# Last batch's routing weights spread on TensorE by 32-row matmuls with a 0/1 matrix, with new step orders for every engine

## Chip, core, metric

One core of a Trainium2 chip runs the whole program. The metric is the device time of one execution in microseconds; the kernel before takes 196.96 us, the median of 3 runs (196.68 to 197.00).

## What is computed

The input x is (8, 16, 16, 128) in fp32: 8 batches of 256 tokens with 128 channels. Three blocks follow one another.

```
# block 1, self-attention of each batch, D = 16
f, g, h = x @ Wf + bf, x @ Wg + bg, x @ Wh + bh
t = gamma * softmax(f g^T) h @ Wv + bv + x
# block 2, on y = layernorm(t)
c = cos(y by head + theta); p = cumprod(c); p[0] = prod(c[1:])     # 8 heads of 16
x1 = layernorm(y + attention(p, p, p) @ W_comb^T + b_comb)
q = cos(x1[:, :8]) * cos(phi); t = t + layernorm(x1 + relu(q @ W1^T + b1) @ W2^T + b2)
# block 3, on u = layernorm(t): 32 experts of 32 hidden units, the best 2 per token
sel = sigmoid(u @ expert_sel^T); w = sel where it is among the top 2, else 0
h[t, e, :] = relu(u[t] @ keys[e]); out = t + sum_e w[t, e] * h[t, e, :] @ values[e]
```

## The kernel before

All 8 batches stay in SBUF; a batch is two tiles of 128 tokens (`TB` = 2) or, transposed, 128 channels by N = 256 tokens. The program is written engine by engine, with a named step per batch for each part of the work: `conv_*` is block 1, `proj_*`, `attn_*` and `ffn_*` are block 2, `norm_second` and `norm_third` are its last normalization and the statistics for block 3, `moe_*` is block 3. A step name exists on several engines: `moe_pair` on TensorE is the matmuls, on VectorE what reads their result. The table `ORDER` gives, for each engine, the place of every step in that engine's program; `run_steps` sorts by place and writes the steps out in that sequence. Engines run their own sequence in order and wait for each other by semaphores only, so `ORDER` sets how batches interleave.

Block 3 of a batch goes like this. `moe_transpose` turns T1 into XTT, `moe_select` computes the router's scores; on VectorE `moe_select` and `moe_topk` make W, 128 tokens by 32 weights for each of the two tiles, with zeros but for two experts per token. Now each weight has to multiply the 32 hidden units of its expert. `moe_spread` on TensorE transposes W into a PSUM bank, ScalarE copies it to WT (32 partitions x 256), SyncE (SP) writes WT to a DRAM buffer (L468), and `moe_rows` reads it back with four DMAs (L475), each of which spreads rows over 32 partitions. The result, WB, holds for each of 8 chunks (EB) of 4 experts (EPB) a 128 x 256 tile of weights. `moe_pair` q (0 to 3) multiplies two chunks of keys by XTT into the single bank `hidden_ps[0]` (L725); VectorE takes max(., 0) times WB in one operation (L1119) and writes HWT; TensorE multiplies HWT by the values and accumulates over the 8 chunks in `moe_ps` (L708). The output group of pair q - 1 is issued inside `moe_pair` q, behind the keys of pair q; that of pair 3 is `moe_output`. The next keys must wait until VectorE has read the bank. At the end VectorE adds XTT (`moe_output`, L1127), and SP stores.

`warm` steps issue one idle-data matmul of 512 columns each by `keep_clock` (L493), into `ffn_ps` early and into `hidden_ps[1]` late; they compute nothing. There are 54, and six more at the very start. `sin_table` on ScalarE (L788) runs a one-column Silu, ahead of cosine steps, which loads the table of functions that also serves Sin and Tanh; Exp stands in another table, which serves Tanh too. The compiler puts a table load before an activation whose function isn't in the table at hand. GpSimd does the splits into bf16 parts (`conv_project`, `ffn_cos`), the reciprocal square roots (`proj_norm`, `norm_second`, `norm_third`), sums such as XR (`conv_scores`, L1196) and T0B, and once `prep_w1`.

The end of TensorE's sequence, with the number of the batch behind the point and W for warm steps:

```
... ffn_output.6 moe_spread.5 moe_pair3.4 W*3 moe_transpose.6 W moe_select.6 W*2 ffn_transpose.7
moe_output.4 ffn_hidden0.7 moe_spread.6 ffn_hidden1.7 moe_pair0.5 ffn_output.7 moe_pair1.5
moe_pair2.5 W*2 moe_transpose.7 W moe_select.7 moe_pair3.5 moe_output.5 moe_pair0.6 moe_spread.7
W moe_pair1.6 moe_pair2.6 moe_pair3.6 moe_output.6 moe_pair0.7 W*7 moe_pair1.7 moe_pair2.7
moe_pair3.7 moe_output.7
```

## Time and profile before

| | |
|---|---|
| time, median of 3 runs | 196.96 us (196.68 to 197.00) |
| span of the profiled execution, first to last instruction | 194.7 us |
| what lies around the span in the median | 2.3 us |
| TensorE / VectorE / ScalarE / GpSimd busy | 180.4 / 128.0 / 109.9 / 91.9 us |
| keys matmuls L725, output matmuls L708 | 34.2 us, 33.3 us |
| idle-data matmuls L493 | 18.5 us |
| granted TensorE clock | 1.00 throughout |
| DMA traffic | 14.08 MB |

The profile is one execution. Busy time of TensorE (PE) counts filler like any other matmul, and the ends of matmuls are modelled, so a group of pipelined matmuls shows some tenths more than the distance to the next one. The chain of waits follows the last instruction back to what released it, step by step; its entries don't overlap, so durations along it can be added. A timeline row is a group of instructions, with the idle time of the engine before it and what ended that in brackets.

### The profile page before, as it was taken

What the parts mean: (1) busy time and instruction counts of PE and PEld (TensorE: products, weight loads), DVE (VectorE), ACT (ScalarE), POOL (GpSimd) and SP (SyncE); (2) the same over time, 40 slices, a digit from 0 to 9 for tenths busy, and PEclk for the clock granted to TensorE, in tenths of its full rate; (3) what the DMA queues carried; (4) which work ended last, traced back from release to release, by engine and by line L of the source; (5) the groups of instructions that cost most, each with busy time, mean ns of one, the idle gap of its engine ahead of it and who ended that gap; (6) DMA issues with size and microseconds to landing.
All of it is one profiled execution on the core that took longest, in us unless ns stands there. A gap on an engine that the chain in (4) does not pass through costs nothing.

```text
span 194.7 us, 4211 instructions
## 1 busy us (share of the span) xinstructions
PE 180.4 (93%) x1402; PEld 127.0 (65%) x1402; DVE 128.0 (66%) x451; ACT 109.9 (56%) x224; POOL 91.9 (47%) x237
## 2 busy tenths in 40 slices
PE   7989789998989999999999999999999969999994
PEld 3556455656665768776776677858867937677672
DVE  0267878576886789688965879686385764763332
ACT  2146798986997884777288798736925223010000
POOL 4665686855386265855651563452442450110000
PEclk9999999999999999999999999999999999999999
DMA  6990000000002600053001440720190074803800
GB/s 153 335 350 6 3 2 2 3 2 3 0 0 79 146 2 0 3 141 84 2 2 37 127 91 10 169 47 3 61 215 32 4 178 103 189 0 96 185 2 27
DMA packets 7174, 14.08 MB, mean 72 GB/s; under 512 B 1120, under 2 KB 5616, under 8 KB 6128
## 3 DMA queue, kind: packets, MB, share of 16 engines
q1 hardware_dynamic: 6848, 13.65, 27.1%
q8 instruction: 11, 0.18, 0.4%
q10 hardware_dynamic: 304, 0.16, 0.3%
q14 instruction: 11, 0.09, 0.2%
HBM read 12.49 MB, written 1.31 MB: 71 GB/s over the span
## 4 chain that ended last, share of the span: by engine, by line
PE 48%; POOL 17%; DVE 15%; ACT 7%; issue 7%; DMA 4%; SPq 1%; POOLq 0%; DVEq 0%; ACTq 0%
PE hidden_ps L725 9%; PE moe_ps L708 8%; PE attn_ps L625 5%; PE sc_ps L611 4%; PE ffn_ps L676 4%; POOL rstd L1171 4%; DMA WB<-w_dram 3%; PE conv_ps L580 2%; PE hidden_ps L493 2%; PE attn_ps L633 1%; POOL YB L1230 1%; PE attn_ps L648 1%; POOL var L1169 1%; DVE HWT L1119 1%; ACT L788 1%
## 5 line engine op out<-in xcount | busy, mean ns | idle before, releaser
L725 PE MATMUL hidden_ps<-XTT,keys_sb 128*128 128x256 f32 x128 | 34.2, 389 | 0.7 <-DVE HWT L1119 0.7
L708 PE MATMUL moe_ps<-HWT,val_sb 128*128 128x256 f32 x128 | 33.3, 384 | 0.0
L1119 DVE SCALAR_TENSOR_TENSOR HWT<-hidden_ps,WB 128x512 f32<-128x512 f32 x32 | 21.9, 685 | 16.1 <-PE hidden_ps L725 13.7
L808 ACT ACTIVATE EB_<-sc_ps 128x1024 f32<-128x1024 f32 x28 | 28.7, 1026 | 5.6 <-PE sc_ps L611 5.4
L708 PEld LDWEIGHTS moe_ps<-HWT,val_sb 128*128 128x128 f32 x128 | 23.7, 190 | 4.7 <-DVE HWT L1119 1.0
L725 PEld LDWEIGHTS hidden_ps<-XTT,keys_sb 128*128 128x128 f32 x128 | 22.1, 190 | 5.5 <-DVE HWT L1119 3.0
L1169 POOL TENSOR_SCALAR var<-mv 128x2 f32<-128x2 f32 x24 | 5.4, 226 | 31.4 <-DVE mv L894 30.5
L611 PE MATMUL sc_ps<-HLT 32*128 32x256 f16 x224 | 17.1, 270 | 1.2 <-ACT EB_ L808 0.7
L1171 POOL TENSOR_TENSOR rstd<-var,minushalf 128x2 f32<-128x2 f32 x24 | 16.8, 700 | 2.0
L625 PE MATMUL attn_ps<-EB_,PA 128*32 128x256 f32 x256 | 16.5, 384 | 0.0
L676 PE MATMUL ffn_ps<-w2T_sb,HID 128*128 128x128 f32 x128 | 16.1, 279 | 0.0
L676 PEld LDWEIGHTS ffn_ps<-w2T_sb,HID 128*128 128x128 f32 x128 | 15.1, 192 | 1.2 <-issue 0.9
L611 PEld LDWEIGHTS sc_ps<-HLT 32*128 32x128 f16 x224 | 8.8, 92 | 8.8 <-issue 4.9
L493 PE MATMUL hidden_ps<-idle_sb 128*128 128x512 bf16 x35 | 11.0, 422 | 1.7 <-DVE idle_sb L885 1.2
L828 ACT ACTIVATE HID<-ffn_ps 128x512 f32<-128x512 f32 x16 | 9.6, 598 | 5.2 <-PE ffn_ps L667 5.1
L788 ACT ACT_TABLE_LOAD x9 | 11.5, 1283 | 0.2
L625 PEld LDWEIGHTS attn_ps<-EB_,PA 128*32 128x32 f32 x256 | 7.0, 109 | 5.6 <-issue 1.6
L834 ACT COPY XTT<-ffn_ps 128x256 f32<-128x256 f32 x8 | 3.0, 369 | 13.1 <-PE ffn_ps L683 13.1
L1260 POOL TENSOR_TENSOR X1B<-X,b_b 128x256 f32<-128x256 f32 x8 | 5.8, 726 | 9.2 <-DVE X L1051 9.2
L1248 POOL COPY LH<-HL 128x256 uint32<-128x256 uint32 x8 | 3.2, 400 | 12.9 <-DVE HL L1023 12.9
L808 ACT ACT_TABLE_LOAD x7 | 9.0, 1283 | 0.1
L890 DVE BATCH_NORM_STATS2 st<-T 128x6 f32<-128x128 f32 x32 | 7.7, 281 | 0.1
(178 smaller groups left out, 367.7 us busy)
## 6 DMA issues: line engine op xcount, KB each, us to landing
WB<-w_dram SPq DMA_DIRECT2D x32, 256.0 KB, 4.5
XT<-in_xT SPq DMA_DIRECT2D x8, 128.0 KB, 5.0
out<-OB SPq DMA_DIRECT2D x8, 128.0 KB, 1.9
X<-in_x SPq DMA_DIRECT2D x7, 128.0 KB, 5.0
keys_raw<-in_keys SPq DMA_DIRECT2D x1, 512.0 KB, 5.8
val_sb<-in_values SPq DMA_DIRECT2D x1, 512.0 KB, 6.6
pb_sb<-in_pb SPq DMA_DIRECT2D x1, 464.0 KB, 5.0
w2T_sb<-in_w2T SPq DMA_DIRECT2D x1, 256.0 KB, 4.9
```

The costliest lines, as they stand in the source:

```text
L493: mm(bank[:, :], idle_sb[:, 0:P], idle_sb[:, :], start=True, stop=True)
L611: last = mm(score_bank(b, p)[:, (2 * i + t) * N:(2 * i + t + 1) * N], HLT[j, 0, h // 4, t * P:(t + 1) * P], HLT[j, side, h // 4, :], start ...
L625: last = mm(attn_ps[32 * j:32 * j + 32, g * N:(g + 1) * N], PA[:, b % 2, t, h, :], EB_[:, h, t, :], start=(t == 0), stop=(t == TB - 1))
L676: last = mm(ffn_ps[:, t * C:(t + 1) * C], HID[:, k, t * P:(t + 1) * P], w2T_sb[:, k, :], start=(k == 0), stop=(k == FB - 1))
L708: last = mm(moe_ps[:, 0:N], val_sb[:, k, :], HWT[:, k % 4, :], start=(k == 0), stop=(k == EB - 1), skip_group_check=True)
L725: last = mm(hidden_ps[0][:, i * N:(i + 1) * N], keys_sb[:, k * EPB:(k + 1) * EPB, :].rearrange("p e h -> p (e h)"), XTT[:, b % 4, :], star ...
L788: fn(turned[:, i:i + 1], minushalf[:, 0:1], ACT.Silu)
L808: fn(EB_[:, 2 * p:2 * p + 2, :, :].rearrange("p h t n -> p (h t n)"), score_bank(b, p)[:, :], ACT.Exp, scale=1.0 / math.sqrt(DK)).then_inc ...
L828: fn(HID[:, 2 * half:2 * half + 2, :].rearrange("p k n -> p (k n)"), ffn_ps[:, :], ACT.Relu).then_inc(s_hid, 1)
L890: last = V.bn_stats(st[:, which, b, t, :], src[:, t, :])
L1119: V.scalar_tensor_tensor(out=HWT[:, half, :].rearrange("p i n -> p (i n)"), in0=hidden_ps[0][:, :], scalar=0.0, in1=WB[:, b % 2, 2 * q:2 * ...
L1171: G.tensor_tensor(rstd[:, which, b, :], var[:, which, b, :], minushalf[:, :], ALU.pow).then_inc(rs, 1)
```

## The change

For the last batch (7) the weights no longer go through DRAM. `moe_topk` writes W four times side by side (W4, 128 tokens x 4 x 32, two operations). `last_turn` transposes it, which puts the 32 x 256 transposed weights on each of the four groups of 32 partitions (WT4). `onehot` is a 0/1 matrix, built by ScalarE from the identity in eight copies (`last_onehot`). `last_spread` on TensorE is eight matmuls with 32 rows of `onehot` as weights and 32 rows of WT4 as data: group q of partitions serves pair q, into one bank each (`last_bank`: banks that batch 7 no longer needs). `last_keys` writes the keys' products to `hidden_ps[0]`, ScalarE applies ReLU and stores to WB, VectorE multiplies the bank of spread weights by that (`last_spread` on VectorE), and `last_out` is the output group. Batches 0 to 6 are computed as before.

`ORDER` is new for all engines. There are 57 warm steps: 8 instead of 3 ahead of `conv_stack` 0, 7 instead of 17 from the last attention step of batch 7 on. The end of TensorE's sequence is now

```
... moe_pair0.4 attn_back.7 ffn_transpose.6 moe_output.3 ffn_hidden0.6 moe_spread.5 attn_combine.7
ffn_hidden1.6 moe_pair1.4 ffn_output.6 moe_pair2.4 moe_pair3.4 W moe_transpose.6 W*2 moe_select.6
moe_output.4 ffn_transpose.7 moe_pair0.5 ffn_hidden0.7 W moe_spread.6 ffn_hidden1.7 moe_pair1.5
ffn_output.7 moe_pair2.5 moe_pair3.5 W*2 moe_transpose.7 W moe_pair0.6 moe_output.5 moe_select.7
moe_pair1.6 moe_pair2.6 moe_pair3.6 last_turn last_keys.0 last_spread last_keys.1 moe_output.6
last_keys.2 last_out.0 last_keys.3 last_out.1 last_out.2 last_out.3
```

VectorE runs `moe_select` and `moe_topk` of batch 5 before `moe_pair0` of batch 4 instead of behind `moe_pair1`. ScalarE's `last_onehot` stands between `moe_spread` 4 and `attn_pair3` 7. GpSimd's `prep_w1` stands behind XR of batches 0 to 3 and ahead of `proj_norm` 0. On SP, stores 2 to 4 come before `moe_spread` 6.

```diff
     "tensor": {
...
-        "moe_pair0": (93, 142, 180, 197, 219, 244, 255, 262),
-        "moe_spread": (101, 131, 166, 187, 210, 229, 242, 256),
-        "moe_pair1": (121, 151, 183, 202, 225, 246, 258, 270),
-        "moe_pair2": (126, 154, 189, 208, 227, 247, 259, 271),
-        "moe_pair3": (130, 157, 191, 213, 230, 253, 260, 272),
-        "moe_output": (136, 172, 196, 216, 240, 254, 261, 273),
+        "moe_pair0": (110, 155, 190, 207, 232, 251, 264),
+        "moe_spread": (118, 145, 175, 199, 223, 237, 254),
+        "moe_pair1": (135, 161, 195, 215, 240, 256, 267),
+        "moe_pair2": (138, 163, 202, 221, 242, 258, 268),
+        "moe_pair3": (143, 169, 204, 228, 243, 259, 269),
+        "moe_output": (152, 186, 210, 235, 249, 265, 274),
+        "last_keys": (271, 273, 275, 277),
+        "last_turn": (270,),
+        "last_spread": (272,),
+        "last_out": (276, 278, 279, 280),
...
     "scalar": {
...
-        "sin_table": (9, 15, 34, 51, 71, 91, 117, 127, 145),
-        "proj_cos": (10, 18, 36, 52, 72, 92, 98, 128),
-        "ffn_cos": (35, 53, 74, 94, 118, 131, 146, 155),
+        "sin_table": (1, 15, 34, 43, 72, 73, 118, 147, 161),
+        "proj_cos": (10, 18, 36, 51, 76, 92, 98, 127),
+        "ffn_cos": (35, 53, 74, 96, 117, 130, 145, 156),
+        "last_keys": (167, 168, 169, 170),
+        "last_onehot": (143,),
+        "last_turn": (166,),
...
     "vector": {
...
-        "moe_select": (54, 76, 108, 127, 147, 162, 171, 181),
-        "moe_topk": (57, 82, 113, 129, 148, 163, 172, 182),
+        "moe_select": (58, 81, 108, 127, 146, 158, 171, 184),
+        "moe_topk": (59, 83, 109, 128, 148, 159, 172, 186),
+        "last_spread": (188, 190, 191, 192),
...
     "gpsimd": {
...
-        "prep_w1": (12,),
-        "proj_split": (9, 13, 22, 29, 37, 47, 50, 59),
+        "prep_w1": (8,),
+        "proj_split": (11, 15, 24, 30, 38, 47, 51, 59),
...
     "sync": {
...
-        "moe_spread": (0, 2, 4, 7, 9, 14, 16, 19),
-        "moe_rows": (1, 3, 6, 8, 12, 15, 18, 20),
-        "store": (5, 10, 11, 13, 17, 21, 22, 23),
+        "moe_spread": (0, 2, 4, 7, 10, 12, 17),
+        "moe_rows": (1, 3, 6, 8, 11, 13, 18),
+        "store": (5, 9, 14, 15, 16, 19, 20, 21),
...
         s_wT = sem("s_wT")
         s_keys_ps = sem("s_keys_ps")
         s_hw = sem("s_hw")
+        s_relu = sem("s_relu")
+        s_wide_ps = sem("s_wide_ps")
+        s_onehot = sem("s_onehot")
         s_out_ps = sem("s_out_ps")
         s_out_sb = sem("s_out_sb")
         x_in = [sem(f"x_in{b}") for b in range(NB)]
...
         SR = sb("SR", [P, NB, TB, E + 6])
         W = sb("W", [P, NB, TB, E])
         WT = sb("WT", [E, 2, N])
+        W4 = sb("W4", [P, TB, P // E, E])
+        WT4 = sb("WT4", [P, N])
+        onehot = sb("onehot", [P, 2, P])
         WB = sb("WB", [P, 2, EB, N])
         HWT = sb("HWT", [P, 4, N])
         OB = sb("OB", [P, 2, N])
...
         def exps_before(b, p):
             n = H // 2 * b + p
             return next((m + 1 for m in range(n - 1, -1, -1) if spare(m // 4, m % 4) == spare(b, p)), 0)
+
+        def last_bank(q):
+            return (conv_ps[:, :], both_ps[:, 0:2 * N], both_ps[:, 2 * N:4 * N], attn_ps[:, :])[q]
         def b16(bank, dt=BF16):
             return bank[:, :].bitcast(dt)
...
                     last = tr(hidden_ps[1][0:E, t * P:(t + 1) * P], W[:, b, t, :], ident[:, :])
                 last.then_inc(s_wT_ps, 1)
+            def last_keys(q):
+                if q == 0:
+                    pe.wait_ge(s_xtT, NB)
+                    pe.wait_ge(s_hw, EB // 2 * (NB - 1))
+                else:
+                    pe.wait_ge(s_relu, q)
+                for i in range(2):
+                    k = 2 * q + i
+                    last = mm(hidden_ps[0][:, i * N:(i + 1) * N], keys_sb[:, k * EPB:(k + 1) * EPB, :].rearrange("p e h -> p (e h)"),
+                              XTT[:, (NB - 1) % 4, :], start=True, stop=True)
+                last.then_inc(s_keys_ps, 1)
+
+            def last_turn(b):
+                pe.wait_ge(s_w, NB)
+                pe.wait_ge(s_wT, NB - 1)
+                pe.wait_ge(s_prob, H // 2 * NB)
+                for t in range(TB):
+                    last = tr(hidden_ps[1][:, t * P:(t + 1) * P], W4[:, t].rearrange("p r e -> p (r e)"), ident[:, :])
+                last.then_inc(s_wT_ps, 1)
+
+            def last_spread(b):
+                pe.wait_ge(s_onehot, 4)
+                pe.wait_ge(s_wT, NB)
+                pe.wait_ge(s_t0, NB)
+                pe.wait_ge(s_z, NB)
+                for i in range(2):
+                    for q in range(4):
+                        rows = slice(32 * q, 32 * q + 32)
+                        last = mm(last_bank(q)[:, i * N:(i + 1) * N], onehot[rows, i], WT4[rows, :], start=True, stop=True)
+                last.then_inc(s_wide_ps, 1)
+
+            def last_out(q):
+                moe_out(NB - 1, q)
+
             def moe_out(b, q):
-
+                if q == 0 and b:
+                    pe.wait_ge(s_out_sb, b)
                 pe.wait_ge(s_hw, EB // 2 * b + q + 1)
                 for i in range(2):
                     k = 2 * q + i
...
                 last.then_inc(s_keys_ps, 1)
                 if q:
                     moe_out(b, q - 1)
-                elif b:
-                    pe.wait_ge(s_out_sb, b)
             def moe_output(b):
                 moe_out(b, 3)
...
                 "ffn_transpose": ffn_transpose, "ffn_hidden": ffn_hidden, "ffn_output": ffn_output,
                 "moe_transpose": moe_transpose, "moe_select": moe_select, "moe_spread": moe_spread,
                 "moe_pair": moe_pair, "moe_output": moe_output,
+                "last_keys": last_keys, "last_turn": last_turn, "last_spread": last_spread, "last_out": last_out,
             })
 
...
                     act.wait_ge(s_hid_ps, 2 * b)
                 copy(QT[:, :], b16(ffn_ps)[0:QK, 0:N]).then_inc(s_qT, 1)
+            def last_keys(q):
+                act.wait_ge(s_keys_ps, EB // 2 * (NB - 1) + q + 1)
+                if q == 0:
+                    act.wait_ge(s_hw, EB // 2 * (NB - 2))
+                fn(WB[:, (NB - 1) % 2, 2 * q:2 * q + 2, :].rearrange("p i n -> p (i n)"), hidden_ps[0][:, :], ACT.Relu).then_inc(s_relu, 1)
+
+            def last_onehot(b):
+                act.wait_ge(s_ident, 6)
+                for q in range(4):
+                    rows = slice(32 * q, 32 * q + 32)
+                    for i in range(2):
+                        at = 32 * q + 2 * q + i
+                        last = copy(onehot[rows, i].rearrange("p (e h) -> p e h", e=EPB),
+                                    ident[rows, at:at + EB * (EPB - 1) + 1:EB][:, :, None].to_broadcast([32, EPB, HE]))
+                    last.then_inc(s_onehot, 1)
+
+            def last_turn(b):
+                act.wait_ge(s_wT_ps, NB)
+                copy(WT4[:, :], hidden_ps[1][:, 0:N]).then_inc(s_wT, 1)
+
             def moe_spread(b):
                 act.wait_ge(s_wT_ps, b + 1)
                 if b >= 2:
...
             run_steps("scalar", {
                 "sin_table": sin_table,
-                "moe_spread": moe_spread,
+                "moe_spread": moe_spread, "last_keys": last_keys, "last_turn": last_turn, "last_onehot": last_onehot,
                 "ffn_transpose": ffn_transpose,
                 "ffn_norm": ffn_norm,
                 "conv_turn": conv_turn,
...
                     last = V.match_replace(SR[:, b, t, :], R8[:, b, t, :], SG[:, b, t, :], 0.0)
                 last.then_inc(s_rest, 1)
                 dve.wait_ge(s_rest, b + 1)
-                V.scalar_tensor_tensor(out=W[:, b], in0=SR[:, b, :, 0:E], scalar=0.0, in1=SG[:, b, :, 0:E],
-                                       op0=ALU.is_equal, op1=ALU.mult).then_inc(s_w, 1)
+                if b < NB - 1:
+                    V.scalar_tensor_tensor(out=W[:, b], in0=SR[:, b, :, 0:E], scalar=0.0, in1=SG[:, b, :, 0:E],
+                                           op0=ALU.is_equal, op1=ALU.mult).then_inc(s_w, 1)
+                else:
+                    four = [P, P // E, E]
+                    for t in range(TB):
+                        last = V.scalar_tensor_tensor(out=W4[:, t], in0=SR[:, b, t, None, 0:E].to_broadcast(four), scalar=0.0,
+                                                      in1=SG[:, b, t, None, 0:E].to_broadcast(four),
+                                                      op0=ALU.is_equal, op1=ALU.mult)
+                    last.then_inc(s_w, 1)
             def moe_pair(b, q):
                 n = EB // 2 * b + q
...
                                        in1=WB[:, b % 2, 2 * q:2 * q + 2, :].rearrange("p i n -> p (i n)"),
                                        op0=ALU.max, op1=ALU.mult).then_inc(s_hw, 1)
+            def last_spread(q):
+                half = slice(2 * (q % 2), 2 * (q % 2) + 2)
+                dve.wait_ge(s_relu, q + 1)
+                dve.wait_ge(s_wide_ps, 1)
+                dve.wait_ge(s_out_ps, EB // 2 * (NB - 1) + q - 1)
+                V.tensor_tensor(HWT[:, half, :].rearrange("p i n -> p (i n)"), last_bank(q),
+                                WB[:, (NB - 1) % 2, 2 * q:2 * q + 2, :].rearrange("p i n -> p (i n)"), ALU.mult).then_inc(s_hw, 1)
+
             def moe_output(b):
                 dve.wait_ge(s_out_ps, EB // 2 * (b + 1))
                 if b >= 2:
...
                 "attn_transpose": attn_transpose, "attn_turn": attn_turn, "attn_combine": attn_combine,
                 "ffn_norm": ffn_norm, "ffn_angle": ffn_angle, "ffn_output": ffn_output,
                 "norm_second": norm_second, "norm_third": norm_third, "moe_select": moe_select, "moe_topk": moe_topk,
-                "moe_pair": moe_pair, "moe_output": moe_output,
+                "moe_pair": moe_pair, "moe_output": moe_output, "last_spread": last_spread,
             })
 
```

## Rows read from the trace of the kernel before

**Rows 1.** The page's busy times, instructions and shares of the span by engine:

```profile
PE 180.4 (93%) x1402; PEld 127.0 (65%) x1402; DVE 128.0 (66%) x451; ACT 109.9 (56%) x224; POOL 91.9 (47%) x237
```

**Rows 2.** Table by stretch: busy us of each engine, clock, DMA share, GB/s:

```profile
60.00:150.00 90.00, 87.37 (x771) 65.91 (x768) 66.58 (x236) 61.84 (x130) 46.00 (x110) 1.00 0.28 68
150.00:174.28 24.28, 22.06 (x123) 16.55 (x122) 15.98 (x70) 4.77 (x13) 7.65 (x17) 1.00 0.41 95
174.28:194.70 20.42, 17.02 (x73) 11.76 (x71) 6.72 (x12) 0.36 (x1) 0.00 (x0) 1.00 0.30 74
```

**Rows 3.** The same table for L493 alone: PE busy, then weight loads:

```profile
150.00:174.28 24.28, 2.76 (x9) 0.89 (x9) 1.00 0.41 95
174.28:194.70 20.42, 2.05 (x8) 0.78 (x8) 1.00 0.30 74
```

**Rows 4.** Chain of waits at the end: start us, us, what:

```profile
175.50 2.33 DMA w_dram<-WT
...
179.11 5.27 DMA WB<-w_dram
...
190.17 1.93 PE moe_ps L708 x8
```

**Rows 5.** Timeline, around the wait: start, us, instructions, idle before:

```profile
183.30 1.67 PE L493 MATMUL hidden_ps<-idle_sb 128*128 128x512 bf16 x7
...
185.21 1.13 PE L725 MATMUL hidden_ps<-XTT,keys_sb 128*128 128x256 f32 x4 [0.24 <-DVE HWT L1119]
...
187.12 1.13 PE L725 MATMUL hidden_ps<-XTT,keys_sb 128*128 128x256 f32 x4
```

**Rows 6.** Chain of waits, groups whose durations serve as prices:

```profile
137.86 0.54 PE sc_ps L611 x8
138.41 1.98 PE ffn_ps L676 x16
...
142.12 1.86 PE attn_ps L625 x32
...
173.93 0.86 PE hidden_ps L725 x4
```

**Rows 7.** PE's timeline, the hole before batch 6's last transpose:

```profile
155.98 0.81 PE L493 MATMUL hidden_ps<-idle_sb 128*128 128x512 bf16 x3
157.74 0.44 PE L683 MATMUL ffn_ps<-ident,T 128*128 128x128 f32 x2 [0.95 <-DVE T L913]
```

**Rows 8.** Groups by line: busy us, mean ns, then idle before by releaser:

```profile
L1119 DVE SCALAR_TENSOR_TENSOR HWT<-hidden_ps,WB 128x512 f32<-128x512 f32 x32 | 21.9, 685 | 16.1 <-PE hidden_ps L725 13.7 <-DMA WB<-w_dram 2.2
...
L788 ACT ACT_TABLE_LOAD x9 | 11.5, 1283 | 0.2
...
L828 ACT ACTIVATE HID<-ffn_ps 128x512 f32<-128x512 f32 x16 | 9.6, 598 | 5.2 <-PE ffn_ps L667 5.1
L808 ACT ACT_TABLE_LOAD x7 | 9.0, 1283 | 0.1
```

**Rows 9.** Timeline of the first 20 us, PE ahead of conv_stack 0:

```profile
7.44 1.49 PE L493 MATMUL ffn_ps<-idle_sb 128*128 128x512 bf16 x3
...
9.18 0.38 PE L555 MATMUL conv_ps<-identb,FGp 128*128 128x128 bf16 x4 [0.25 <-issue]
```

**Rows 10.** GpSimd's timeline, first and last instruction around prep_w1:

```profile
26.99 0.24 POOL L1176 TENSOR_TENSOR w_c<-pa_sb,phi_t 128x32 f32<-128x32 f32 x1
...
29.72 0.62 POOL L1240 TENSOR_TENSOR PA<-SC,CS 128x240 f32<-128x240 f32 x1
```

**Rows 11.** ACT's timeline, two table loads and the Exp behind each:

```profile
78.29 1.28 ACT L808 ACT_TABLE_LOAD   x1
80.80 1.02 ACT L808 ACTIVATE EB_<-sc_ps 128x1024 f32<-128x1024 f32 x1 [1.23 <-PE sc_ps L611]
...
115.03 1.28 ACT L808 ACT_TABLE_LOAD   x1
116.33 1.02 ACT L808 ACTIVATE EB_<-sc_ps 128x1024 f32<-128x1024 f32 x1
```

128 lines of the change are left out of this document (64 added, 64 removed), and 30 rows, old and new, of the table ORDER.

## The prediction

> **What bounds the kernel now.** I read the shares of the span first: TensorE (PE) is busy 93% of a span of 194.7 us and no other engine comes near it [rows 1]. A busy PE is not a useful PE here: part of it is idle-data filler from the helper `keep_clock` (L493). So I next took the table by stretches twice, once for everything and once for L493 alone [rows 2, 3]. From 60 to 150 us PE is 87.37 of 90 us busy with no filler: that part is plainly PE-bound. From 150 us on it isn't. Between 150.00 and 174.28 us PE is busy 22.06 us, 2.76 of them filler, so 24.28 - 19.30 = 4.98 us are lost; between 174.28 us and the end of PE's work at 192.10 us it is busy 17.02, 2.05 of them filler, so 17.82 - 14.97 = 2.85 us are lost. Together 7.8 us, in 42 us. The granted clock is 1.00 in all these rows, the 2.4 GHz level, so the loss is waiting, not clock.
>
> Then the chain of waits of the end, to see which wait ends last [rows 4]. The last batch's weights leave SBUF at 175.50 us and are back, spread, at 179.11 + 5.27 = 184.38 us: 8.9 us through DRAM. PE hides most of that under batch 6's expert work, which is held back for it, but runs out of it: at 183.30 us seven fillers begin and the next real matmul waits until 185.21 us [rows 5], 1.9 us. After that key pairs and output pairs alternate at 1.91 us per pair [rows 5], while the two matmul groups in a pair need 0.86 us each by the chain (four instructions, two matmuls of 256 columns; [rows 6]): 1.72 us, so each hand-over to VectorE costs 0.19 us. The other loss lies earlier: from 155.98 to 157.74 us PE has three fillers (0.81 us) and then nothing (0.95 us), waiting for batch 6's T1 [rows 7].
>
> **The change, part by part.** The profiled execution is compared in span, 194.7 us; the runs' median is 196.96 us, 2.3 us around the span, which nothing here alters.
>
> (1) The trip through DRAM of batch 7 goes, with its SP issues (five) and the need to hold work back. In the new PE order batch 6's pairs run right up to `last_turn`, and what was held back fills the earlier holes: `moe_pair3` of batch 5 goes ahead of `moe_transpose` of batch 7, `moe_pair0` of batch 6 ahead of its `moe_select`. What must remain of the 7.8 us: 7 fillers placed where 17 stood in this part (7 x 0.21 = 1.5 us at the rate of [rows 5]; they stand where PE waits anyhow), four hand-overs between adjacent pairs (4 x 0.19 = 0.8 us), and some 1 us around transposes and selections, which each wait for a copy on ScalarE (ACT). That is 3.3 us, and 4.5 us are gained. Bounds: only the 1.9 us at 183.30 come back, or up to 5.7 us with 2.1 left.
>
> (2) New PE work. `last_turn` transposes blocks of 128 columns of weights where the old turn had 32; the streamed length is the same, so I take 0.15 us more (bounds 0 and 0.44, half of an L725 group). The spread is 8 matmuls with 32 rows of weights, 256 fp32 columns each, four row groups, four banks. No such instruction is in the trace. Nearest rows: 16 column-tiled fp32 matmuls of L625 take 1.86 us, so 8 take 0.93, where they would take 8 x 0.43 = 3.4 us one after another; and L611, fp16 with 32-row tiles, takes 0.54 us for 8 matmuls of 256 columns, against 8 x 0.107 = 0.85 one by one (0.107 is half a 512-column filler of 0.21) [rows 5, 6]. So row groups do run side by side, at least two. I take 1.0 us, the L625 case, which has the same type and size; bounds 0.9 and 3.4. Parts (1) and (2): 4.5 - 1.15 = 3.3 us gained.
>
> The chain that takes the trip's place is short and covered: two 128x128 operations for W4 on VectorE (at most 2 x 0.35 us, half of an L1119 each, in place of one smaller), turn, a copy on ACT of half the size of L828's 0.60 us, spread, then a 0.69 us multiply like L1119 [rows 8]. Under turn and copy lies `last_keys` 0 (0.86 us). The ReLUs are one 0.60 us ACT instruction each (L828 [rows 8] has the same shape); ACT is idle then, and PE has 0.86 to 1.0 us of other work between two `last_keys`. VectorE's four multiplies of 0.69 us lie under output groups of 0.86. If that cover failed, each round would cost the 0.19 us of a hand-over, 0.8 us in all.
>
> The Trainium skill (TensorEngine Tiling (Array Packing), Key Properties) speaks against the spread: changing the tiling mode drains the engine. In this trace L611, a 32-row group, stands between 128-row groups at 0.54 us for its 8 matmuls in the chain, with the next group starting right behind it at 138.41 us [rows 6]. By the rule two drains would be added in the tail; at the 0.18 us by which seven fillers outlast their count (1.67 against 7 x 0.213, [rows 5]) they would be 0.4 us, and the time 195.0 instead of the one below.
>
> (3) The front. Before `conv_stack` 0 stand eight fillers instead of three. Three took 1.49 us there, from 7.44 us [rows 9], 0.43 us apiece, the 1.2 GHz level; the step behind them began at 9.18 us, 0.45 us after they allowed it (7.44 + 3 x 0.43 = 8.73). Five more at 0.21 us are 1.06, less 0.45 of slack: 0.6 us later on the path that fills the pipeline; at the slow rate 2.15 - 0.45 = 1.7 us. Against that, GpSimd's `prep_w1` leaves the place where it stands between batch 3's `conv_project` and batch 1's `proj_split`: it ran from 26.99 us until PA at 29.72 us [rows 10]. That returns between 0 and 2.7 us on batch 1's chain; I take 0.4, as conv_project 3 comes later in PE's new order and `conv_scores` 4 comes before PA. Net 0.2 us lost.
>
> (4) ACT's tables. Exp stands in one table, Sin in another: loads stand at `sin_table` (9 at L788) and at the first Exp behind each (7 at L808, one at L782), with the first of all 18 in all [rows 8]. A load doesn't wait for the semaphore of its activation: the one at 78.29 us ran 1.28 us while its Exp waited until 80.80 us [rows 11]. In the new order `sin_table` no longer stands ahead of every first Sin, so `proj_cos` 0, 3, 5, 7 and `ffn_cos` 4, 6 load for themselves; if the table loaded for a bare Sin isn't the one for `sin_table`'s function, steps 6 and 7 of `sin_table` load again behind them: 22 loads, else 20. 1.28 us each, two to four of them new. Two fall in the front under waits; two fall behind ACT's work near 112 and 142 us. There too stands `last_onehot`: eight copies of 128 columns, each between a quarter and half of L828's 0.60 us for 512 columns: 1.2 to 2.4 us of ACT, taken as 1.6, just before batch 7's last Exp. PE has an FFN output group and a context group between that Exp's scores and its use. I charge 0.7 us of the 4 to 7 us of new ACT work; bounds 0 and 4.2 (two loads and 1.6 us of copies in full).
>
> (5) SP. Stores 2 to 4 now stand ahead of batch 6's weights; each is one issue whose wait has ended by then. But `moe_pair0` of batch 6 comes sooner after `moe_spread` 6, whose trip needs the same 8.9 us as batch 7's [rows 4]. Three pairs (3 x 1.72 to 1.91), an FFN output group (1.98 [rows 6]) and the keys (0.86) make 8.0 to 8.6 us, plus transposes and waits: cover just about equal to the trip. Up to 1 us of new waiting, 0 taken.
>
> Sum: -4.5 + 1.15 + 0.2 + 0.7 = -2.4 us; 196.96 - 2.4 = 194.6 us (span 192.3).
>
> **The rivals.** (B) ACT becomes the late engine, slower: its extra loads and the eight copies fall in full before PE's needs near 112 and 142 us: 4.2 us instead of 0.7, which gives 198.1 us. It decides from 3.1 us of charged ACT time on. For it: ACT has long Exp runs there; against: in 60-150 us it is busy 61.84 of 90 us [rows 2]. (C) The change doesn't deliver its new order's gain: the hole at 155.98 stays, since it ends on batch 6's own normalization on VectorE (the transpose at 157.74 us is released by T [rows 7]), and only the 1.9 us come back: -1.9 + 1.15 + 0.9 = +0.1, 197.1 us. Against it: the selection steps of batch 5 no longer stand in that chain. (D) The row groups don't overlap in fp32: 3.4 us for the spread, 197.0 us. (E) Everything packs: 2.1 us left of the losses and the front gives back more, 192.6 us. (F) Each table load leaves ACT empty for about as long again as it takes: two late loads then cost 2 x 1.3 = 2.6 us more, 197.2 us. Against it: the Exp behind a load begins as soon as its scores are there [rows 11], and behind the one at 115.03 us, ready long before, it begins at 116.33 us, 0.02 us after the load's end [rows 11]. The Trainium skill (ScalarE: Activation LUTs, What ACT_TABLE_LOAD costs) has this rule: it counts 2.66 us for a switch, a drain included; by that, 197.4 us. The trace doesn't agree.
>
> **How the numbers follow.** Forecast 0.57 (its own range 193.6 to 195.9), B 0.14, C 0.12, D 0.05, E 0.10, F 0.02. A measurement of this kernel tells 0.2%, 0.4 us, from nothing. Faster than 196.56: the forecast, E and a fifth of C, D and F together, 0.71; within: somewhat over half of these three, 0.11; slower: B and the rest, 0.18. The range 192.6 to 197.2 leaves out B and half of E, two in ten.
>
> **What would show it.** No L475 issue after batch 6's; no fillers after `moe_pair0` 6; eight spread matmuls about 1.0 us in the chain; the last stretch from batch 7's weights to the end PE without gaps at about 9 us instead of 18; L493 fewer than 3 us after 150 us; 20 or 22 table loads; FGp-to-stack start near 9.8 us. Wrong if PE's idle time between 100 and 150 us grows by over 1 us (B), if the hole before T1 of batch 6 stays (C), or if the spread takes 2 us or more (D).

## The result and the profile after

The changed kernel takes 191.07 us (median of 4 runs, 189.62 to 191.61); the kernel before took 196.82 us in the same comparison (195.24 to 197.00). The ratio is 0.972, 95% interval 0.966 to 0.978: 5.75 us less, more than twice the 2.4 us of the forecast and outside its range. The ratios leave out executions in a second, slower state and the medians keep them, so the two can differ by some tenths of a per cent.

The page of the kernel after: busy times and the chain's shares by engine (beside [rows 1]).

```profile
PE 179.7 (95%) x1413; PEld 128.3 (68%) x1421; DVE 130.0 (69%) x452; ACT 117.8 (62%) x240; POOL 90.7 (48%) x237
...
PE 69%; ACT 13%; DVE 10%; issue 5%; POOL 2%; ACTq 0%; DVEq 0%; POOLq 0%
```

PE is about as long at work as before (179.7 against 180.4 us), in a span 5.2 us shorter (189.5 against 194.7 us). ScalarE has 7.9 us more, for four more table loads (22 against 18) and the new steps. No DMA stands among the engines of the chain.

The chain of the kernel after, its end (start, length, what): the keys of batch 6 are L777, `last_turn` is L737, `last_keys` L728, the spread L748, output groups L760.

```profile
173.29 1.05 PE hidden_ps L777 x4
...
175.21 1.05 PE hidden_ps L777 x4
...
177.12 0.22 PE hidden_ps L737 x2
177.34 0.90 PE hidden_ps L728 x4
178.23 0.41 PE conv_ps L748
...
179.31 1.06 PE hidden_ps L728 x4
180.37 0.86 PE moe_ps L760 x4
...
185.75 1.15 PE moe_ps L760 x4
```

Before, 16.6 us passed from the moment batch 7's weights left SBUF (175.50 us) to PE's end at 192.10 us [rows 2, 4]; now it is 186.90 - 177.12 = 9.8 us from the turn, and but for 0.02 us of issue the chain holds no wait in it. The spread takes 179.31 - 178.23 = 1.08 us. The hand-overs are still there: batch 6's last two key groups start 1.92 us apart where two groups of 0.86 us make 1.72, as in [rows 5].

To see where 5.2 us came from, I set the table by stretches for everything against the one for the fillers (columns: busy TensorE, its instructions, granted clock, DMA). Before, from 45 us on, first everything, then L493:

```profile
45.00:60.00 15.00, 13.95 (x135) 1.00 0.00 1
60.00:105.00 45.00, 43.61 (x400) 1.00 0.21 50
105.00:125.00 20.00, 19.52 (x174) 1.00 0.37 87
125.00:150.00 25.00, 24.24 (x204) 1.00 0.35 84
150.00:192.10 42.10, 39.08 (x194) 1.00 0.37 87
...
45.00:60.00 15.00, 2.16 (x7) 1.00 0.00 1
150.00:192.10 42.10, 4.81 (x17) 1.00 0.37 87
```

After, the same two tables (the fillers are L510 here):

```profile
45.00:60.00 15.00, 14.37 (x140) 1.00 0.00 1
60.00:105.00 45.00, 43.97 (x406) 1.00 0.23 54
105.00:125.00 20.00, 18.76 (x168) 1.00 0.46 105
125.00:150.00 25.00, 24.63 (x201) 1.00 0.22 52
150.00:186.90 36.90, 36.19 (x192) 1.00 0.31 77
...
45.00:60.00 15.00, 0.98 (x3) 1.00 0.00 1
150.00:186.90 36.90, 1.73 (x5) 1.00 0.31 77
```

Time lost is the stretch less the busy time that isn't filler. The last column is the mended kernel of the experiments (`b1_tables_three`), whose rows stand further down.

| stretch | lost before | lost after | lost, mended |
|---|---|---|---|
| 45 to 60 us | 3.21 | 1.61 | 1.70 |
| 60 to 105 | 1.39 | 1.03 | 0.16 |
| 105 to 125 | 0.48 | 1.24 | 0.00 |
| 125 to 150 | 0.76 | 0.37 | 0.08 |
| 150 to PE's end | 7.83 | 2.44 | 2.48 |
| sum | 13.67 | 6.69 | 4.42 |

7.0 us less are lost and 1.8 us of useful busy time are more, 1.15 of it the spread; the other 0.6 us aren't traced, and with modelled ends the rows are good to some tenths. The last row is what the prediction dealt with. Of the four rows above it, which it had left alone, three give back 2.4 us, and in the row of 105 to 125 us 0.8 us are lost anew.

A second view, free of modelled ends, is the start of a step ahead of which both kernels have done the same work: `ffn_transpose` 0 starts at 44.15 us before and 44.14 after, `ffn_output` 1 at 64.74 and 63.97, 3 at 105.34 and 103.66, 4 at 123.97 and 122.95, 5 at 138.34 and 137.06, `moe_transpose` 6 at 157.74 and 155.82, and PE ends at 192.10 and 186.90. So the lead is 0, 0.8, 1.7, 1.0, 1.3, 1.9 and 5.2 us. Single executions scatter here: a kernel with the orders of the kernel before until behind `ffn_output` 5 (`m1_batch5_early_trip` below) starts that step at 137.56 us, 0.8 us ahead of the kernel before.

### The profile page after: what moved, and what is told of

Its sections match the earlier page's. It is cut to its first block, busy times and chain, and to the rows that moved or that the text cites. A ratio compares the mean times of both kernels' runs of the same rounds, so it can differ in the third digit from the quotient of the medians.

```text
span 189.5 us, 4247 instructions
## 1 busy us (share of the span) xinstructions
PE 179.7 (95%) x1413; PEld 128.3 (68%) x1421; DVE 130.0 (69%) x452; ACT 117.8 (62%) x240; POOL 90.7 (48%) x237
## 3 DMA queue, kind: packets, MB, share of 16 engines
HBM read 11.44 MB, written 1.28 MB: 67 GB/s over the span
## 4 chain that ended last, share of the span: by engine, by line
PE 69%; ACT 13%; DVE 10%; issue 5%; POOL 2%; ACTq 0%; DVEq 0%; POOLq 0%
PE moe_ps L760 13%; PE hidden_ps L777 11%; PE ffn_ps L693 7%; PE sc_ps L628 6%; PE attn_ps L642 5%; ACT EB_ L859 3%; PE ffn_ps L510 3%; PE conv_ps L597 2%; PE hidden_ps L728 2%; PE hidden_ps L510 2%; PE conv_ps L560 2%; PE attn_ps L665 2%; ACT L839 2%; PE ffn_ps L684 2%; PE ffn_ps L708 2%
## 5 line engine op out<-in xcount | busy, mean ns | idle before, releaser
L760 PE MATMUL moe_ps<-HWT,val_sb 128*128 128x256 f32 x128 | 33.1, 382 | 0.0
L777 PE MATMUL hidden_ps<-XTT,keys_sb 128*128 128x256 f32 x112 | 30.3, 393 | 0.0
L760 PEld LDWEIGHTS moe_ps<-HWT,val_sb 128*128 128x128 f32 x128 | 23.8, 190 | 3.8 <-DVE HWT L1207 0.4
L1198 DVE SCALAR_TENSOR_TENSOR HWT<-hidden_ps,WB 128x512 f32<-128x512 f32 x28 | 19.1, 682 | 6.2 <-PE hidden_ps L777 5.9
L777 PEld LDWEIGHTS hidden_ps<-XTT,keys_sb 128*128 128x128 f32 x112 | 19.1, 190 | 4.5 <-DVE HWT L1198 1.7
L642 PE MATMUL attn_ps<-EB_,PA 128*32 128x256 f32 x256 | 17.1, 385 | 0.4 <-ACT EB_ L859 0.4
L510 PE MATMUL ffn_ps<-idle_sb 128*128 128x512 bf16 x37 | 10.8, 412 | 0.1
L1122 DVE SCALAR_TENSOR_TENSOR X<-Z,rstd,pb_sb 128x128 f32<-128x128 f32 x16 | 4.9, 347 | 6.6 <-POOL rstd L1341 6.6
L510 PE MATMUL hidden_ps<-idle_sb 128*128 128x512 bf16 x18 | 6.8, 463 | 1.3 <-DVE idle_sb L956 1.2
L1339 POOL TENSOR_SCALAR var<-zsq 128x2 f32<-128x2 f32 x8 | 1.6, 204 | 13.2 <-ACT ZQ L903 13.2
```

What stands on the lines that cost most here:

```text
L510: mm(bank[:, :], idle_sb[:, 0:P], idle_sb[:, :], start=True, stop=True)
L642: last = mm(attn_ps[32 * j:32 * j + 32, g * N:(g + 1) * N], PA[:, b % 2, t, h, :], EB_[:, h, t, :], start=(t == 0), stop=(t == TB - 1))
L760: last = mm(moe_ps[:, 0:N], val_sb[:, k, :], HWT[:, k % 4, :], start=(k == 0), stop=(k == EB - 1), skip_group_check=True)
L777: last = mm(hidden_ps[0][:, i * N:(i + 1) * N], keys_sb[:, k * EPB:(k + 1) * EPB, :].rearrange("p e h -> p (e h)"), XTT[:, b % 4, :], star ...
L1198: V.scalar_tensor_tensor(out=HWT[:, half, :].rearrange("p i n -> p (i n)"), in0=hidden_ps[0][:, :], scalar=0.0, in1=WB[:, b % 2, 2 * q:2 * ...
```

## Experiments

Sequences are written as in the chapter on the kernel before; `ORDER` holds them as place numbers. Names with a number are steps of that batch.

**1. The spread without the new orders, and the new orders without the spread.** `e1_oldorder_spread`:

```diff
 tensor, old order up to moe_pair0.6:
- moe_spread.7 W moe_pair1.6 moe_pair2.6 moe_pair3.6 moe_output.6 moe_pair0.7 W*7 moe_pair1.7 moe_pair2.7 moe_pair3.7 moe_output.7
+ last_turn moe_pair1.6 moe_pair2.6 moe_pair3.6 last_keys.0 last_spread last_keys.1 moe_output.6 last_keys.2 last_out.0 last_keys.3 last_out.1 last_out.2 last_out.3
 scalar: + last_onehot behind moe_spread.5
```

> Only the way of spreading is changed: old step orders on every engine up to the last batch's weights, then the new spread and the new closing steps. Theory 1 (the gain needs the new orders as well: the trip lets go of work that only a new order can put into the earlier holes): the 1.9 us wait before the last batch's pairs goes, three hand-overs of 0.19 us go, 1.2 us of new TensorE work come: 196.8 - 1.9 - 0.6 + 1.2 = 195.5 us. Theory 2 (the trip itself was the whole loss, the orders are worth nothing): about 191 to 192 us.

Measured: 194.79 us beside 196.34 before, ratio 0.995 (0.991 to 0.999): near theory 1, far from theory 2. `e2_neworder_trip`, the other way round:

```diff
 tensor, new order up to moe_pair3.6:
- last_turn last_keys.0 last_spread ... last_out.3
+ moe_spread.7 moe_output.6 moe_pair0.7 W*30 moe_pair1.7 moe_pair2.7 moe_pair3.7 moe_output.7
```

> New orders, but the last batch's weights go through DRAM again; 30 idle matmuls stand in the wait. Nothing is held back for the trip now: of some 9.3 us from the turn to the landed rows only an output group and a key group (1.7 us) are covered, and 1.2 us of spread and wider turn go. Theory 1: 191.1 - 1.2 + 7.5 = 197.4 us, slower than the kernel before, so order and spread depend on each other. Theory 2 (the new order is good by itself): 192 to 194 us.

Measured: 197.55 us, ratio 1.006 (1.002 to 1.011): theory 1. Its PE timeline shows the whole trip as filler and wait:

```profile
178.57 6.64 PE L502 MATMUL hidden_ps<-idle_sb 128*128 128x512 bf16 x30
186.60 1.13 PE L769 MATMUL hidden_ps<-XTT,keys_sb 128*128 128x256 f32 x4 [1.40 <-DVE HWT L1190]
```

The two parts don't add up: spread alone some -1.5 us by the medians, orders alone +1.2, both -5.75. The spread is worth 6.5 us in the new order and a quarter of that in the old one, where, as I read it, batch 6 still stands ready as cover for a trip that no longer exists.

**2. Which half of the orders.** The cut lies on TensorE behind `moe_spread` 4 (136.2 us in the kernel after), on VectorE behind `moe_pair2` of batch 3 (about 133 us), on ScalarE behind `ffn_hidden0` 4 (about 120 us). What stands ahead of it is the front part below. `h1_newfront_oldend` has the new sequences up to the cut, the old ones and the trip behind; `h2_oldfront_newend` the reverse, with the spread.

> New step orders on all engines up to moe_spread 4, old ones behind that, weights of the last batch through DRAM as before. Theory 1 (the new order of the first 137 us is worth the 1.3 us by which ffn_output 5 starts sooner, and the end keeps it): 196.8 - 1.3 = 195.5 us. Theory 2 (all the gain is in the end): 196.8 us.

> Old step orders up to moe_spread 4, new ones behind it, with the spread on TensorE. Theory 1 (front and end add up): 191.1 + 1.3 = 192.4 us. Theory 2 (all the gain is in the end): 191.1 us.

Measured: h1 196.38 us, ratio 1.002 (0.998 to 1.006); h2 191.55 us, ratio 0.978 (0.972 to 0.984). Both lie nearer to theory 2. The second half carries 4.8 us by the medians, more than the 3.3 that the prediction gave it; the first half looks worth nothing. Both needed a closer look.

**3. How late may the new order begin?** `h3_last35us_new` has old orders up to batch 4's last pair (about 154 us on TensorE).

```diff
 all engines: old order up to moe_pair3.4, new order and spread behind
 scalar: + last_onehot behind ffn_cos.7, ahead of moe_spread.5
```

> Old step orders on every engine up to the expert work of batch 4 (pair 3, about 150 us), the new orders and the spread on TensorE only behind it. The kernel with the new orders from 125 us on took 191.55 us, the one with the spread alone 194.79. Theory 1: what was undersized is the packing of the last 40 us, where the trip no longer holds work back; the order before 150 us gives nothing. Then this kernel is at 191.6 us, within 0.4. Theory 2: part of the gain comes from the new order between 125 and 150 us, which brings batch 6 to its transposes some 0.6 to 1.9 us earlier. Then 192.3 to 193.5 us, and moe_transpose 6 starts as late as in the kernel before while the stretch behind it is as long as in the kernel after.

Measured: 196.14 us beside 196.86, ratio 0.996 (0.992 to 1.000). Nearly the whole gain is gone; both theories missed. Its PE timeline, and its table by stretches behind that hole (length, busy TensorE, instructions, granted clock, DMA share, GB/s):

```profile
163.91 1.76 PE L777 MATMUL hidden_ps<-XTT,keys_sb 128*128 128x256 f32 x4 [2.72 <-DVE HWT L1198]
```

```profile
163.00:164.00 1.00, 0.09 (x1) 1.00 0.00 0
164.00:165.00 1.00, 1.00 (x3) 0.64 0.00 0
165.00:167.00 2.00, 2.00 (x6) 0.50 0.25 82
```

The 2.72 us are batch 5's weights: they leave ScalarE at 154.73 us and are back at 163.09. The new order of the end wants batch 5's products earlier than the old order selects its weights. Part of this hole, and of the slower clock behind it, is the experiment's own: the 2.0 us of `last_onehot` stood ahead of that copy. So the next two kernels bring that selection forward, and h4 has `last_onehot` behind the copy.

```diff
 vector:  ... attn_turn.7
+ moe_select.5 moe_topk.5
  moe_pair0.4 attn_combine.7 moe_pair1.4
- moe_select.5 moe_topk.5
 tensor: moe_select.5 ahead of moe_pair0.4; moe_spread.5 ahead of moe_pair1.4 instead of behind ffn_output.6
 scalar: moe_spread.5 ahead of ffn_cos.7 (last_onehot behind both)
```

`h4_batch5_early` is h3 with this edit, `m1_batch5_early_trip` the kernel before with it.

> The kernel with the old orders up to 150 us and the new ones behind, with one more change: batch 5's selection is brought forward as in the new orders (on VectorE moe_select 5 and moe_topk 5 ahead of moe_pair0 of batch 4, on TensorE moe_spread 5 ahead of moe_pair1 of batch 4, on ScalarE ahead of ffn_cos 7), and last_onehot stands behind batch 5's copy. Without that the run took 196.14 us and TensorE waited 2.72 us at 161.2 us for batch 5's weights from DRAM, with 3.5 us at the 1.2 GHz level behind it. Theory 1: batch 5's trip through DRAM is what the new order of 125 to 150 us is good for, and this small part of it brings the rest: 191.5 to 192.5 us, no hole before batch 5's first product, granted clock 1.00. Theory 2: the gain of the new order lies in more than that: 193.5 to 195.5 us.

> The kernel before, with nothing but batch 5's selection brought forward in the same way; batch 7's weights still go through DRAM. Theory 1: an earlier trip of batch 5 is worth something only where the work behind it may run sooner, and here batch 5's and 6's products are held back as cover for batch 7's trip: 196.8 us, within 0.4. Theory 2: the earlier selection is worth 1 us or more by itself, also in the old orders: under 196 us.

Measured: h4 193.01 us beside 195.53, ratio 0.985 (0.980 to 0.991); m1 195.82 us beside the same 195.53, ratio 1.002 (0.998 to 1.006). h4 falls between its two theories: the small edit turns -0.4% into -1.5%, and its DRAM hole is gone. The rest up to h2's -2.2% isn't pinned on one edit (the intervals overlap, the executions, 192.15 to 193.44 and 190.81 to 191.98 us, don't); the trace of h4 shows 1.30 us before T1 of batch 6 and 0.8 us in two waits at 145 to 147 us. By itself, with the trip still there (m1), the early selection is worth nothing, as theory 1 had it: its time is under theory 2's 196 us, but so is that of the kernel before in this comparison.

**4. Taken away from the packed kernel.** `r1_batch5_late` is the mended kernel `s1_tables_onehot` (below) with batch 5's selection on VectorE and its spread on TensorE and ScalarE back in their old places; TensorE's `moe_select` 5 stays.

> The kernel after with mended table loads and last_onehot moved (188.56 us), and batch 5's selection and spread put back where the old orders have them: on VectorE behind moe_pair1 of batch 4, on TensorE and ScalarE behind ffn_output 6 and ffn_cos 7. Theory 1: batch 5's trip through DRAM then ends after TensorE wants its products (here batch 5's first product follows right behind moe_select 6), with a hole of 2 us or more and a slower clock behind it: 191 to 193.5 us. Theory 2: the trip still ends in time, as the whole kernel is packed: 188.6 us, within 0.5.

Measured: 190.74 us beside 196.39, ratio 0.973 (0.969 to 0.978), against 188.56 us and 0.959 (0.954 to 0.963) for s1: 2.2 us lost. Its chain of waits goes through the trip again, 7.9 us from 150.28 to 158.19 us:

```profile
150.28 1.45 DMA w_dram<-WT
...
153.02 5.17 DMA WB<-w_dram
...
159.02 1.13 PE hidden_ps L777 x4
```

The hole there is 0.87 us, not 2, and the granted clock stays at 1.00; the wait before T1 of batch 6 is 1.10 us where s1 has 0.39. So the early selection serves two ends: the trip, and VectorE's work for batch 6, ahead of which the selection stands in r1. The loss is real, but 190.74 us lies just under the range expected, as the hole is smaller and the clock holds.

**5. ScalarE's table loads.** The prediction had counted 22 loads, or 20; the profile shows 22. `s1_tables_onehot` is the kernel after with:

```diff
 scalar: sin_table.0/.3/.5/.7 directly ahead of proj_cos.0/.3/.5/.7, sin_table.6/.8 directly ahead of ffn_cos.4/.6
 scalar: last_onehot ahead of moe_transpose.6 instead of ahead of attn_pair3.7
```

> The kernel after, with six of the table loads by sin_table put back directly ahead of the first cosine behind an Exp, and last_onehot moved behind batch 7's last cosine instead of ahead of its last Exp. ScalarE then has 19 or 20 table loads instead of 22, and 2.0 us of copies less before 145 us. Theory 1: the extra loads and the copies lie beside TensorE's work and cost nothing; the time is that of the kernel after, 191.1 us within 0.4. Theory 2: they cost the 0.7 us that the prediction charged, 0.66 of it seen between 105 and 124 us: 190.4 us.

Measured: 188.56 us (188.37 to 188.97) beside 196.86: 2.5 us faster than the kernel after, three and a half times the 0.7 us of theory 2. ScalarE's timeline in the kernel after:

```profile
111.06 1.28 ACT L873 ACT_TABLE_LOAD   x1
112.36 0.21 ACT L873 ACTIVATE QC<-QA 128x16 f32<-128x16 f32 x1
112.59 1.28 ACT L839 ACT_TABLE_LOAD   x1
113.88 0.20 ACT L839 ACTIVATE turned<-minushalf 128x1 f32<-128x1 f32 x1
...
114.72 1.28 ACT L859 ACT_TABLE_LOAD   x1
116.01 1.02 ACT L859 ACTIVATE EB_<-sc_ps 128x1024 f32<-128x1024 f32 x1
```

and in s1:

```profile
110.04 1.28 ACT L839 ACT_TABLE_LOAD   x1
111.33 0.20 ACT L839 ACTIVATE turned<-minushalf 128x1 f32<-128x1 f32 x1
111.44 0.20 ACT L873 ACTIVATE QC<-QA 128x16 f32<-128x16 f32 x1
...
112.32 1.28 ACT L859 ACT_TABLE_LOAD   x1
```

Three loads stand in a row of work in which ScalarE never waits; the middle one is only there because the table loaded for a bare Sin isn't the one for `sin_table`'s Silu. TensorE, on its timeline, waits for the Exp behind them:

```profile
117.18 0.61 PE L628 MATMUL sc_ps<-HLT 32*128 32x256 f16 x8 [1.24 <-ACT EB_ L859]
```

In s1 that wait doesn't exist. A second load cost TensorE 0.88 us: the table loaded for the bare Sin of `proj_cos` 5 (88.68 us) doesn't serve Tanh, so another load falls ahead of the router's scores, for which `ffn_transpose` 3 waits. In s1 the same Tanh finds its table and the load stands behind it. The kernel after, then s1:

```profile
95.13 1.28 ACT L891 ACT_TABLE_LOAD   x1 [0.55 <-PE ffn_ps L708]
...
96.94 0.30 PE L675 MATMUL ffn_ps<-identb,QS 128*75 128x128 bf16 x2 [0.88 <-ACT SE L891]
```

```profile
95.08 0.47 ACT L891 ACTIVATE SE<-ffn_ps,rstd 128x32 f32<-128x32 f32 x2 [0.55 <-PE ffn_ps L708]
```

The load at 95.13 us also stood behind a wait of 0.55 us and began only when the input of its Tanh was there. With 0.18 us before an Exp at 140.29 us TensorE's three waits for ScalarE make 2.3 us, and s1 has none of them. At the steps with equal work ahead s1's lead is 0.14 us at `conv_stack` 0 (10.05 against 10.19), 1.03 us at `ffn_output` 3 (102.63 against 103.66; the wait at 96.94 us lies between) and 2.33 us at `ffn_output` 4 (120.62 against 122.95). `s2_tables_only` has the loads mended and `last_onehot` in its place.

> The kernel after with the six table loads put back ahead of the first cosine, and last_onehot left where it is, ahead of batch 7's last Exp. With last_onehot moved too it took 188.56 us. Theory 1: the 2.5 us came from the loads: 1.0 us by 99 us (cosine of batch 5's projection), 1.3 us at 111 to 117 us (a cosine's load, sin_table's load and Exp's load in one row), 0.3 us at 140 us. Then this kernel is at 188.6 us, within 0.4. Theory 2: the eight copies cost their length on the way to batch 7's last Exp: 189.3 to 190.3 us.

Measured: 189.17 us (187.53 to 189.54), ratio 0.965 (0.959 to 0.970), between the two theories and not told apart from s1 by the intervals (both medians are set against that of the kernel after, 191.07 us, from another comparison). Its trace keeps one 0.18 us wait for that Exp at 138.67 us, which s1 lacks, and otherwise nothing that names the copies. So the loads cost about 2 us, and the copies, by the medians, something between 0 and 0.6.

**6. The front.** `f1_three_fillers`: the kernel after with `W*3` instead of `W*8` ahead of `conv_stack.0`. `b1_tables_three`: s1 with the same.

> The kernel after with three idle-data matmuls ahead of conv_stack 0, as in the kernel before, instead of eight. Theory 1: the five extra ones delay the first batch by 1.0 us (conv_stack 0 begins at 10.19 instead of 9.18 us) and that delay is made up before 45 us, where TensorE is not the bound: 191.1 us, within 0.4, and ffn_transpose 0 starts at the same place, 44.1 us. Theory 2: the delay reaches the end: 190.1 to 190.5 us. A third outcome, slower than 191.5, would say that the fillers hold the clock or an order that the rest needs.

> The kernel after with the table loads put back, last_onehot moved, and three instead of eight idle-data matmuls ahead of conv_stack 0. The first two gave 188.56 us, the third alone 190.49 instead of 191.1. Theory 1: both are on the path and add up: 187.9 us, within 0.4. Theory 2: the 0.6 us of the front is within what one execution of this kernel differs from another at its start: 188.6 us.

Measured: f1 190.49 us (ratio 0.967, 0.962 to 0.972), b1 187.98 us (ratio 0.960, 0.955 to 0.965; six runs from 187.97 to 187.99). Both are 0.6 us below their partners, theory 2 for f1 and theory 1 for b1. For f1 the intervals overlap (the kernel after ran from 189.62 to 191.61 us); b1's executions stand clear of s1's 188.37 to 188.97. b1 is the fastest version. Its table by stretches, everything and then the fillers:

```profile
45.00:60.00 15.00, 14.28 (x142) 1.00 0.01 2
60.00:105.00 45.00, 44.84 (x422) 1.00 0.27 67
105.00:125.00 20.00, 20.00 (x181) 1.00 0.36 84
125.00:150.00 25.00, 24.92 (x192) 1.00 0.23 56
150.00:183.60 33.60, 32.85 (x169) 1.00 0.31 77
...
45.00:60.00 15.00, 0.98 (x3) 1.00 0.01 2
150.00:183.60 33.60, 1.73 (x5) 1.00 0.31 77
```

`h6_newfront_tables_oldend` is h1 with `sin_table` 0, 3, 5 and 6 moved as in s1, that is all that lie in the front part.

> New orders up to 125 us, old ones and the trip through DRAM behind, as in the kernel that took 196.38 us, but with the table loads before 125 us put back ahead of the first cosine. Theory 1: the new order of the front gains 2 to 3 us, which its doubled loads took away; with them mended this kernel is at 193.7 to 194.6 us. Theory 2: the end with its trip absorbs what the front brings, since the same cover is used up: 195.8 to 196.5 us.

Measured: 193.97 us beside 196.39, ratio 0.990 (0.985 to 0.994). That is theory 1. So the front part is worth 2.4 us, and its own table loads had hidden just that. h6 still has two waits, 0.95 us at 128.02 and 0.18 at 132.64 us (for `attn_context1`'s and `attn_back`'s copies), that neither whole order has; they come of the cut, so the front part may be worth up to 3.5 us. s1, without the cut, is 3.5 us ahead of the kernel before at `ffn_output` 5 (134.82 against 138.34 us).

**7. One row group.** `d1_one_rowgroup` leaves out the weights of pairs 1 to 3: it spreads those of pair 0 four times. Its output differs; its time shows what the row groups are worth.

```diff
- last = mm(last_bank(q)[...], onehot[rows, i], WT4[rows, :], start=True, stop=True)
+ last = mm(last_bank(q)[...], onehot[0:32, i], WT4[0:32, :], start=True, stop=True)
```

> The kernel after, but all eight spread matmuls read partitions 0 to 31 of the 0/1 matrix and of the weights, so that they use one row group of TensorE; the spread weights of groups 1 to 3 are then those of group 0. Theory 1: the 1.08 us of the spread in the chain come from four row groups running side by side. On one group they run one after another, 8 x 0.37 to 0.48 us = 3.0 to 3.8 us in the chain, and the kernel takes 193.0 to 193.8 us. Theory 2: eight such matmuls take about 1.1 us in any case, or the extra time lies under VectorE's and ScalarE's work: 191.1 us, within 0.5.

Measured: 193.88 us, ratio 0.983 (0.978 to 0.989), 2.8 us slower than the kernel after. Its chain:

```profile
178.58 0.62 PE conv_ps L748 x2
179.21 0.86 PE sc_ps L748 x4
...
181.80 0.43 PE attn_ps L748 x2
```

From 178.58 to 182.23 us, 3.65 us instead of 1.08: the four fp32 row groups run side by side, and the whole difference reaches the end, as theory 1 had it.

**8. The clock behind a hole.** e1's profiled execution showed the clock at its lower level behind the hole before T1 of batch 6. `c1_oldorder_fillers` adds `W*4` ahead of `moe_transpose.6` and a W behind it.

> Old orders with the spread on TensorE, as in the kernel that took 194.79 us, and five more idle-data matmuls: four in the hole ahead of moe_transpose 6 and one behind it. There the granted clock fell from 1.00 to 0.50 for some 3.5 us behind the hole. Theory 1: the clock falls because TensorE stood idle, with the fillers it stays at 1.00 and 1.0 to 1.7 us come back: 193.1 to 193.8 us. Theory 2: the fall isn't tied to that hole or doesn't reach the end: 194.8 us, within 0.4.

Measured: 194.83 us, ratio 0.994 (0.991 to 0.997), e1's time: theory 2, as a statement on the median. The mean granted clock of single executions says the rest: in e1 it was 0.990 to 0.991 in 3 of 10 (195.6 to 196.2 us) and at least 0.998 in the others (at most 195.1 us); in c1 0.999 or more in all 13, none above 195.12 us. The fillers leave the median where it was. That they take away the slowest third is likely but not shown: 3 of 10 against 0 of 13 comes by chance about once in fifteen times.

## Why the prediction was wrong

- **The bound.** "From 60 to 150 us PE is 87.37 of 90 us busy with no filler: that part is plainly PE-bound", and the loss between 45 and 60 us was never looked at. That is the step that failed: it put the new orders ahead of 150 us at nothing. Before 150 us 5.8 us were lost from 45 us on, 3.2 of them between 45 and 60, partly under seven fillers. The new orders brought PE to the same work 1.7 us sooner by 105 us although the loads held them back (2.7 us in s1). h6 measures 2.4 us or more for the front part; between there and 154 us lies the earlier selection of batch 5, without which the new end is worth 0.7 us (h3).
- **(1) and (2), the end.** Forecast: 4.5 gained, 1.15 of new work, 3.3 net. From `moe_transpose` 6 to PE's end: 34.36 us before, 31.08 after, 3.3 us net. Lost from 150 us on 2.44 instead of 3.3. The spread took 1.08 us for 1.0 forecast. The hand-overs stayed, at 0.1 to 0.2 us each, as forecast for batch 6, and the cover meant for the last batch didn't take them away: `last_keys` 1, 2 and 3 start 1.92 and 1.82 us apart (179.31, 181.23, 183.05 us) for 1.72 us of matmuls. That the net came out right was luck in the cut, as the term was read as a matter of the last 42 us: with new orders only there (h3) it is worth 0.7 us. These orders need batch 5's weights some 5 us earlier (`moe_spread` 5 at 146.99 us in the kernel after, 152.54 in h3), which I had not seen as part of the change. The earlier selection is worth 2.2 us (r1) to 3.1 (h3 to h4 by the medians, 2.1 by the ratios, with `last_onehot`'s place in it).
- **(3) The front.** Five fillers: 0.6 forecast, 0.6 measured twice (f1, within the noise; b1, clear of it), although `conv_stack` 0 came at 10.19 and not 9.8 us. The delay lasts: `ffn_transpose` 0 starts at 43.40 us in f1, at 44.14 in the kernel after. Against the kernel before, the other moves of the front had made up for it by 44 us (44.14 against 44.15 us), and GpSimd's PA of batch 1 starts at 29.67 us where it was 29.72; 0.2 lost was forecast. `prep_w1`'s place by itself was not tried. The 0.43 us apiece of [rows 9] are twice the 0.21 us of later fillers, but the clock column reads 1.00 there, so that this was the 1.2 GHz level isn't shown.
- **(4) ScalarE.** 22 was one of the two counts given. The charge of 0.7 us is a term that was mis-sized: 2.5 us with the copies (s1), about 2 of them loads. The rule "a load doesn't wait for the semaphore of its activation" came from [rows 11]; at 95.13 us one did begin only with its input. And the two tables were told apart for Silu but not for Tanh. In the new order one such load and a row of three stood where ScalarE had no wait left for them: 0.88 and 1.24 us of TensorE's time.
- **(5) SP.** No wait for batch 6's weights shows in the kernel after: 0, as forecast.
- **The rivals.** B had the right engine with a charge of 4.2 us, of which 2.5 came, and it was outweighed. C fell: the hole before T1 of batch 6 is 0.39 us where it was 0.95. D fell by d1. E had the right direction, but with a smaller loss in the end and more from the front it stopped at 192.6 us, 1.5 us short. The 1.08 us of the spread are 0.22 more than d1's 0.215 us per instruction give for four rounds (0.86). By the Trainium skill (TensorEngine Tiling (Array Packing), Key Properties) changing the tiling mode drains TensorE, so two drains would stand around the spread, which the prediction had priced at 0.4; the trace leaves about half of that. F fell: in both timelines the next instruction starts within 0.03 us of a load's end. The Trainium skill (ScalarE: Activation LUTs, What ACT_TABLE_LOAD costs) counts a drain of about as long again with each load; the trace doesn't agree.

The errors had opposite signs. By the runs: the front part with its fillers -2.4 to -3.5 us (h6), its loads +2.4 (h1 against h6), the order behind with the spread -4.8 (h2), together -4.8 to -5.9 for 5.75 measured. The forecast had +0.2, +0.7 and -3.3 in these places. So of the 3.35 us that it fell short, 1.5 lie behind the cut and 0.9 to 2.0 in the front part. What stays open is the 1.5 us or so between h4 and h2, and which of the many moves of the front part gives the 2.4 us.

## What to carry over

When a change removes a wait and reorders everything, subtract useful work from every stretch, not only from the one with the wait: 97% busy over 90 us still hid 2.6 us, and the 15 us next to it another 3.2. Trace each cover backwards too: work that may now start sooner needs its own inputs sooner, and here another batch's trip through DRAM had to move with it. And look for table loads where ScalarE has no wait: one of 1.28 us ahead of an Exp cost TensorE 1.24 us here. Keep the one-column call that loads the shared table directly ahead of the first function that needs it.
